# Two of a group's 32 units of maxima by ScalarE's copies and a tree on GpSimd

## The chip, the cores and the metric

One core of a Trainium2 chip. The metric is the device time of one execution in microseconds (us), median over runs; lower is better. TensorE is called PE here, VectorE DVE, ScalarE ACT, GpSimd POOL, and SyncE SP, as in the profile.

## The reference, cut to what matters

The input is 2048 tokens of width 128, in 16 heads of 8. Four layers follow each other: a causal attention, a block with a full attention and a mixture of experts, a linear attention, and the same block (same weights) again. The change touches the full attention, which so runs twice:

```python
def _L0_ffn_ref(x, ln1_g, ln1_b, Wqkv, bqkv, Wo, bo, ...):
    ...
    scores = jnp.einsum('bqhd,bkhd->bhqk', q, k) / jnp.sqrt(jnp.float32(dh))
    attn = jax.nn.softmax(scores, axis=-1)
    ctx = jnp.einsum('bhqk,bkhd->bqhd', attn, v).reshape(b, s, d)
    x = x + ctx @ Wo + bo
    ...
```

## The kernel before

`attention(causal, tag)` builds all three softmax attentions. Queries and keys are split in bf16 parts that lie under one another in 48 rows of a half of the array's 64-row halves (two heads of a pair side by side in `QT` and `KT`), so one matmul of 48 rows gives the float32 score. The work goes in 16 **groups**: four chunks of 512 queries by four quads of heads. In a full attention a group has 16 **steps**, one for each tile of 128 keys, 256 steps in all.

A step of the main path, in the order in which PE takes it: four matmuls of transposed scores, 128 keys x 512 queries each, one for each head (`pe_scores`, L837, called S0 to S3 below); then the four value products of the step before (`pe_values`, L850, eight instructions, called V below). ACT takes the exponential of each score bank (`act_exp`, L947, E0 to E3). The scores go round three banks of PSUM (4, 5 and 7; a fourth joins only in the attention's last steps), in the order in which `next_entry` deals them out; `bank_free` makes PE wait until ACT has drained the bank's entry before.

The exponential needs each query's maximum first. It goes in by three rows that are put under the queries in `QT` (rows 48 to 50), so the maxima of group i must be there before its first step. They are made in **units**: a unit is 128 queries by 512 keys of two heads (a pair), two matmuls of 48 rows into two banks of their own (`pe_unit`, L817) and one reduction by DVE of 128x1024 straight from PSUM (`dve_unit`, L889), double buffered over four banks. A group has 4 tiles of queries x 2 pairs x 4 parts of the keys = 32 units. The planner `attention_schedule` spreads them over the steps so that group i's units end before step start[i] - 3; in a full attention that makes two in each step, and PE sends their four matmuls between the S0 to S3 of the step (first unit's halves behind S0 and S1, second unit's behind S2 and S3).

Around a group's border come, in steps counted from its start: at 12 the last units of the next group, after which DVE takes the maximum over the four parts (`dve_maxima`, L896) and POOL splits its negative into three bf16 parts by four small instructions (`pool_minus`, L908 to L914); at 14 the job "rows" ahead of S0: four transposes by PE (L860), a copy by ACT (L868), two DMAs by SP (L875) into `QT`; at step 1 of the next group ACT copies the finished accumulator (`act_keep`, L953) ahead of E0; at step 2 the job "ctx", four float32 transposes by PE (L882) and a copy by ACT (L960); at step 4 DVE's reciprocal (L927) and POOL's product (`pool_context`, L935). All engines take their instructions in the written order of the steps.

Of the kernel before, what the change touches and what calls it, by code (L numbers as in the profile page):

```python
# [12 lines left out]
P = 128  # L13
T, D, H, DH = 2048, 128, 16, 8
TILES = T // P
NG = 8
CHUNK = 512
# [23 lines left out]
TERMS = len(Q_PARTS)  # L41
MROW = TERMS * DH
HALF = PAIRS // 2
E1 = DH + 1


def attention_schedule(causal):

    keys = [CT * (b + 1) if causal else TILES for b in range(NQ)]
    groups = [(b, g) for b in range(NQ) for g in range(QUADS)]
    start = [0]
    for b, g in groups:
        start.append(start[-1] + keys[b])
    steps = [(i, kt) for i, (b, g) in enumerate(groups) for kt in range(keys[b])]
    units, made = [], [0.0]
    for i, (b, g) in enumerate(groups):
        shapes = []
        for tt in range(CT):  # L60
            seen = (CT * b + tt + 1) * P if causal else T
            for part in range(-(-seen // UNIT)):
                width = min(UNIT, seen - UNIT * part)
                for pair in range(2):
                    shapes.append((i, tt, pair, part, width, causal and UNIT * part + width == seen))
        units += sorted(shapes, key=lambda u: u[3]) if i == 0 else shapes
        for u in units[len(made) - 1:]:
            made.append(made[-1] + 0.115 + 2 * u[4] / 960)

    due = [(start[i] - GAP, made[max(k for k, u in enumerate(units) if u[0] == i) + 1]) for i in range(len(groups))]  # L70
    begin = -keys[0] - GAP
    at, corner = [], (begin, 0.0)
    while len(at) < len(units):
        rate, to = max(((w - corner[1]) / (t - corner[0]), (t, w)) for t, w in due if t > corner[0])
        while len(at) < len(units) and made[len(at) + 1] <= to[1] + 1e-9:
            at.append(min(to[0] - 1, math.floor(corner[0] + (made[len(at)] - corner[1]) / rate + 1e-6)))
        corner = to

    assert all(at[k] < start[u[0]] - GAP for k, u in enumerate(units))
    tail = at[-1] + 1  # L80


    early = [[(w, pair, c) for pair in range(2) for w in range(2 if c == 0 else 1)]
             for c in range(1 if causal else CHUNKS)]
    later = [(w, pair, c) for pair in range(2, PAIRS if causal else HALF) for c in range(len(early)) for w in range(2 if c == 0 else 1)]
    rate = 2 if causal else 1
    sched = []
    for st in range(begin, len(steps) + 5):
        e = {"units": [k for k in range(len(units)) if at[k] == st], "jobs": []}
        if st < 0:  # L90
            e["jobs"] += [("spread", j) for j in later[rate * (st - begin):rate * (st - begin + 1)]]
        for i, (b, g) in enumerate(groups):
            if st == start[i] - 2:
                e["jobs"].append(("rows", i))
            if st == start[i + 1] + 2:
                e["jobs"].append(("ctx", i))
        sched.append((st, e))

    hand = {}
    for k, op in enumerate((("keep", 0), ("out", 0), ("keep", 1), ("out", 1), ("turn", 0), ("keep", 2), ("out", 2), ("turn", 1), None, None,  # L100
                            ("turn", 2))):
        hand[tail + 1 + k] = op or ("", 0)
    return keys, groups, start, steps, units, early, sched, hand, tail


def build(nc, x, a_wq, a_wk, a_wv, a_wo, l_wqkv, l_bqkv, l_wo, l_bo, ln1_g, ln1_b, f_wqkv, f_bqkv,
# [404 lines left out]

    def attention(causal, tag=None):
        s = phase_sems("attention", (*(f"spread{n}" for n in range(3)), "st", "mv", "ve", "rstd", "xh", "turned", "xt", "qk", "a0", "r1", "a1", "a2k", "a2q", "vp", "vt", "u",
                                     "filled", "drained", "score", "max", "part", "minus", "rows", "pv", "kept", "rcp", "done", "masked", "bv", "bvo", "bo", "uve", "ur",
                                     *(f"g_{n}" for n in HAND), *(f"h_{n}" for n in HAND)))
        keys, groups, start, steps, units, early, sched, hand, tail = attention_schedule(causal)
        n_steps, n_groups = len(steps), len(groups)

        ready = tag == "first"
# [246 lines left out]

        def pool_residual(pool):

            pool.tensor_scalar(VE[:, :], var, 1e-5, None, ALU.add).then_inc(s["uve"], 1)
            pool.wait_ge(s["uve"], 1)  # L770
            if ready:
                pool.wait_ge(s["g_xh"], CT)
            else:
                pool.wait_ge(s["xh"], TILES)
            pool.tensor_tensor(RSTD[:, :], VE[:, :], MHALF[:, :], ALU.pow).then_inc(s["ur"], 1)
            pool.wait_ge(s["ur"], 1)
            for i in range(TILES):
                pool.tensor_scalar(U[:, i * P:(i + 1) * P], X[:, i * P:(i + 1) * P], MV[:, 2 * i:2 * i + 1], RSTD[:, i:i + 1],
                                   ALU.subtract, ALU.mult).then_inc(s["u"], 1)
            pool.wait_ge(s["u"], TILES)  # L780
            u = U[:, :].rearrange("p (t d) -> p t d", d=D)
            pool.wait_ge(s["bo"], 1)
            pool.tensor_tensor(u, u, BO.unsqueeze(1).to_broadcast([P, TILES, D]), ALU.add).then_inc(s["u"], 1)
# [8 lines left out]

        spread_seen, drained_seen = set(), [0]

        def pe_unit(pe, u, heads=(1, 0)):
            i, tt, pair, part, width, diagonal = units[u]
            b, g = groups[i]
            if heads[0] == 1:
                if u >= 2:
                    pe.wait_ge(s["max"], u - 1)  # L800
                for w, c in ((0, part), (1, b)):
                    mine = (w, 2 * g + pair, c)
                    if ("spread", mine) in place:
                        if place["spread", mine] >= drained_seen[0]:
                            drained_seen[0] = place["spread", mine] + 1
                            pe.wait_ge(s["drained"], drained_seen[0])
                    elif batch_of(*mine) not in spread_seen:
                        spread_seen.add(batch_of(*mine))
                        pe.wait_ge(s[f"spread{batch_of(*mine)}"], n_batch[batch_of(*mine)])
                if diagonal and u < 8:  # L810
                    pe.wait_ge(s_half, 16 * 8)
            for h in heads:
                r, f = half(h), half(h, MROW)
                q = qt_[f, 2 * g + pair, CHUNK * b + P * tt:CHUNK * b + P * tt + P]
                k = kt_[f, 2 * g + pair, UNIT * part:UNIT * part + width]
                dst = MB[u % 2][:, CHUNK * h:CHUNK * h + width]
                ins = pe.matmul(dst, q, k, start=True, stop=not diagonal)  # L817
                if diagonal:
                    for m in range(2):
                        ins = pe.matmul(dst[:, width - P:width], ID2[r, P * m:P * m + P], MQK2[r, P * m:P * m + P],  # L820
                                        start=False, stop=m == 1)
            if heads[-1] == 0:
                ins.then_inc(s["score"], 1)
# [67 lines left out]
        def dve_maxima(dve, i, u_end):  # L891
            b, g = groups[i]
            dve.wait_ge(s["max"], u_end)
            if i:
                dve.wait_ge(s["minus"], i)
            dve.tensor_reduce(NM[:, 0:16].rearrange("p (t h) -> p t h", h=QUAD), mx_[:, i % 2, :, :, 0:parts[b]], AX.X, ALU.max,  # L896
                              negate=True).then_inc(s["part"], 1)
# [66 lines left out]
        with nc.Block() as block:  # L964
# [21 lines left out]
            def _(pool):  # L986
# [14 lines left out]
                else:  # L1001
                    pool_residual(pool)
                for st, e in sched:
                    if st in masks:
                        pool_mask(pool, st)
                    if st - 4 in start[1:]:
# [8 lines left out]
            def _(dve):  # L1015
# [39 lines left out]
                for st, e in sched:  # L1055
# [12 lines left out]
                        after.dve_turn(dve, op[1], op[1])  # L1068
                    elif op and op[0] == "out":
                        if not causal:  # L1070
                            dve.wait_ge(s["u"], TILES + 1)
                        after.dve_out(dve, op[1], op[1])
                        after.dve_norm(dve, op[1], op[1])

            @block.scalar
            def _(act):
# [36 lines left out]
                for st, e in sched:  # L1113
                    if st - 1 in start[1:]:
                        act_keep(act, start.index(st - 1) - 1)
                    for kind, i in e["jobs"]:
                        if kind == "spread":
                            act_spread(act, i)
                        elif kind == "rows":
                            act_rows(act, i)  # L1120
                        else:
# [6 lines left out]
            def _(pe):  # L1128
# [47 lines left out]
                for st, e in sched:  # L1176
                    own = list(e["units"])
                    for kind, i in e["jobs"]:
                        if st < 0 and own:
                            pe_unit(pe, own.pop(0))  # L1180
                        if kind == "spread":
                            pe_spread(pe, i)
                        elif kind == "rows":
                            pe_rows(pe, i)
                        else:
# [544 lines left out]
```

## Time and profile before

| | |
|---|---|
| time, median of 3 runs | 2270.51 us (2268.51 to 2279.1) |
| the profiled execution: time | 2269.9 us |
| its span, first to last instruction | 2268.2 us |
| DVE / ACT / POOL busy over the span | 80% / 72% / 14% |
| the two full attentions' steps | about 540 to 1166 us, and 1493 to 2118 us of the span |

A row of a timeline begins with the start in us from the span's start and the duration of the merged instructions; in brackets stands the idle time of the engine before them and what ended it. PEld is PE's weight load.

### The profile page before, as it was taken

How to read it: one execution, taken by the hardware profiler on the slowest of the kernel's cores; microseconds unless marked ns; L12 is line 12 of the kernel's file. 1: busy time of each engine (PE TensorE's matmuls, PEld its weight loads, DVE VectorE, ACT ScalarE, POOL GpSimd, SP SyncE). 2: the span in 40 equal slices, each digit the busy share in tenths (PEclk: the TensorE clock that was granted, in tenths of full speed). 3: DMA queues.
4: the chain of work that ended last, by engine and by line, in shares of the span. 5: the costliest groups of instructions: out<-in, count | busy, mean ns of one | idle time of the engine just before them, and what ended most of it. 6: DMA issues, size and time to landing. Idle time of an engine off the chain costs nothing. (4 is left out here: it accounts for less than half of the span.)

```text
span 2268.2 us, 37104 instructions
## 1 busy us (share of the span) xinstructions
PE 2029.7 (89%) x13815; PEld 684.6 (30%) x13815; DVE 1816.5 (80%) x2255; ACT 1635.5 (72%) x3314; POOL 309.1 (14%) x559
## 2 busy tenths in 40 slices
PE   7878999977999999999988868689999999999886
PEld 3322222231222222222236744312222222222375
DVE  6778899739999999999823478699999999997333
ACT  5667888873888888888863432558888888888633
POOL 2211111132000000000012243500000000000122
PEclk9889999997999999999988979879999999999889
DMA  4310000003000000000011100140000000001011
GB/s 101 75 25 2 2 1 2 1 10 61 11 1 1 2 1 1 1 1 1 2 42 53 41 1 1 23 55 3 1 1 1 1 1 1 1 1 39 5 57 55
DMA packets 42230, 39.04 MB, mean 17 GB/s; under 512 B 6085, under 2 KB 34850, under 8 KB 42066
## 3 DMA queue, kind: packets, MB, share of 16 engines
q1 hardware_dynamic: 40018, 32.63, 7.0%
q0 software_dynamic: 2048, 4.20, 0.6%
q8 instruction: 105, 1.72, 0.3%
q14 instruction: 59, 0.48, 0.1%
HBM read 14.52 MB, written 7.86 MB: 10 GB/s over the span
## 5 line engine op out<-in xcount | busy, mean ns | idle before, releaser
L889 DVE TENSOR_REDUCE MX<-PS 128x2 f32<-128x1024 f32 (+2 forms) x1344 | 1526.8, 1180 | 108.8 <-PE PS L817 71.8
L947 ACT ACTIVATE AR<-PS 128x512 f32<-128x512 f32 (+2 forms) x2688 | 1349.7, 589 | 210.0 <-PE PS L837 208.3
L817 PE MATMUL PS<-KT,QT 48*128 48x512 bf16 (+3 forms) x2688 | 845.0, 386 | 64.7 <-DVE MX L889 53.7
L837 PE MATMUL PS<-QT,KT 51*128 51x512 bf16 (+2 forms) x2688 | 801.1, 379 | 44.6 <-ACT AR L947 11.4
L850 PE MATMUL PS<-AR,V 128*9 128x512 f32 (+3 forms) x5376 | 689.0, 585 | 3.2 <-ACT AR L947 2.2
L837 PEld LDWEIGHTS PS<-QT,KT 51*128 51x128 bf16 x2688 | 203.0, 94 | 778.6 <-ACT AR L947 645.8
L817 PEld LDWEIGHTS PS<-KT,QT 48*128 48x128 bf16 x2688 | 187.9, 94 | 310.2 <-DVE MX L889 288.8
L850 PEld LDWEIGHTS PS<-AR,V 128*9 128x9 f32 x5376 | 80.1, 88 | 161.7 <-issue 135.7
L908 POOL CAST MP<-NM 128x16 bf16<-128x16 f32 x48 | 9.5, 198 | 744.2 <-DVE NM L896 744.2
L935 POOL TENSOR_TENSOR XH<-AR,RC 128x128 f32<-128x128 f32 x48 | 19.5, 406 | 606.6 <-PE PS L837 480.6
L1498 ACT ACTIVATE AR<-PS,AR 128x128 f32<-128x128 f32 x192 | 54.4, 372 | 41.3 <-PE PS L1550 41.3
L920 POOL TENSOR_SCALAR_AFFINE_SELECT AR<-AR 128x512 f32<-128x512 f32 x64 | 40.6, 634 | 225.0 <-ACT AR L947 224.8
L868 ACT COPY AR<-PS 12x512 bf16<-12x512 bf16 x48 | 27.6, 575 | 51.0 <-PE PS L860 50.9
L1550 PE MATMUL PS<-AR 128*128 (+1 forms) x384 | 53.5, 284 | 5.9 <-DVE AR L1435 3.9
L960 ACT COPY AR<-PS 128x512 f32<-128x512 f32 x48 | 28.1, 586 | 42.2 <-PE PS L882 42.2
L1435 DVE COPY AR<-QT 128x512 f32 x48 | 20.6, 428 | 46.5 <-PE PS L1550 45.0
L1667 ACT COPY AR<-PS 128x512 f32<-128x512 f32 (+1 forms) x48 | 21.4, 481 | 46.3 <-PE PS L1658 39.3
L820 PE MATMUL PS<-MQK,ID 64*128 64x128 bf16 x512 | 52.4, 223 | 0.0
L927 DVE RECIPROCAL RC<-AR 128x16 f32<-128x16 f32 x48 | 11.7, 244 | 47.9 <-ACT AR L960 47.9
L1558 PE MATMUL PS<-AR 128*128 128x128 f32 x384 | 50.1, 275 | 0.0
L1550 PEld LDWEIGHTS PS<-AR 128*128 128x128 f32 x384 | 46.2, 191 | 11.9 <-issue 8.8
L1341 POOL DMA_INDIRECT AR<-slot_out_dram,AR x32 | 30.5, 954 | 134.8 <-DMA slot_out_dram<-AR 125.6
(206 smaller groups left out, 1380.5 us busy)
## 6 DMA issues: line engine op xcount, KB each, us to landing
KT<-AR SPq DMA_DIRECT2D x36, 128.0 KB
QT<-AR SPq DMA_DIRECT2D x48, 96.0 KB
QT<-in_L_ffn_W_dram SPq DMA_DIRECT2D x2, 2048.0 KB, 8.3
AR<-slot_in_dram SPq DMA_DIRECT2D x12, 256.0 KB, 4.3
slot_out_dram<-AR SPq DMA_DIRECT2D x48, 64.0 KB, 1.5
W2S<-in_L_ffn_W_dram SPq DMA_DIRECT2D x8, 256.0 KB, 4.9
slot_in_dram<-AR SPq DMA_DIRECT2D x1, 1536.0 KB, 7.3
QT<-AR SPq DMA_DIRECT2D x96, 6.0 KB
```

What stands on the lines that cost most here:

```text
L817: ins = pe.matmul(dst, q, k, start=True, stop=not diagonal)
L820: ins = pe.matmul(dst[:, width - P:width], ID2[r, P * m:P * m + P], MQK2[r, P * m:P * m + P], start=False, stop=m == 1)
L837: pe.matmul(dst[:, lo:CHUNK], k, q, start=True, stop=True).then_inc(s["filled"], 1)
L850: ins = pe.matmul(ACC[32 * h:32 * h + E1, lo:CHUNK], v1_[:, kt, QUAD * g + h, :], pr[:, h, lo:CHUNK], start=kt == 0, stop=kt == keys[b] - 1)
L889: dve.tensor_reduce(mx_[:, i % 2, tt, 2 * pair:2 * pair + 2, part], src, AX.X, ALU.max).then_inc(s["max"], 1)
L920: pool.affine_select(out=seen, in_=seen, compare_op=ALU.is_ge, fill=0.0, base=0, pattern=[[0, QUAD], [1, P]], channel_multiplier=-1).then_ ...
L947: act.activation(dst, bank(bank_of[n])[:, lo:CHUNK], ACT.Exp, scale=SCALE).then_inc(s["drained"], 1)
L960: act.copy(CN[i % 2], bank(bank_of[n])).then_inc(s["drained"], 1)
L1341: pool.indirect_dma_start(out=YG[:, P * t:P * t + P], out_offset=None, in_=ys, in_offset=bass.IndirectOffsetOnAxis(ap=IDX[:, t:t + 1], axi ...
L1498: ins = act.activation(HTS[i][:, P * f:P * f + P], HB[i][:, P * f:P * f + P], ACT.Gelu, bias=B1C[i][:, f:f + 1])
L1550: ins = pe.matmul(HB[i][:, P * f:P * f + P], W1C[i][:, P * f:P * f + P], XTS[:, bass.ds(j * P, P)], start=True, stop=True)
L1558: ins = pe.matmul(YB[i][:, 0:D], HTS[i][:, P * f:P * f + P], W2C[i][:, P * f:P * f + P], start=f == 0, stop=f == FC - 1)
```

## The change

For each group but the first, up to two units, those of the last tile of queries and the last part of the keys, for pair 1 and pair 0, leave the list of units. Each becomes a **side**: two jobs, one for each head (half), in two steps one after the other. A half is one matmul of 48 rows by PE into a bank of the score rotation, ahead of S0, and one copy by ACT of 128x512 from there into a buffer in SBUF, ahead of E0. The pair 1 sides lie at steps 4 and 5 of the group before, those of pair 0 at steps 13 and 14 of the group before that, which is 3 and 2 ahead of the previous group's start; the one that would lie before step 0 is left out, so an attention has 15 + 14 = 29 sides, 58 halves. Two steps after a side's start in its list POOL takes the maximum by a tree of 9 levels: at each, max(a - b, 0) + b of two halves of the buffer, as three instructions with a wait between (27 in all, from 128x512 elements down to 128x2); the last writes the place in `MX` that DVE's reduction wrote. `dve_maxima` waits for the trees of its group too. The semaphores `uve` and `ur` are folded into `u`. The causal attention has no sides.

```diff
+    units, made, sides = [], [0.0], []
     for i, (b, g) in enumerate(groups):
+        if i and not causal:
+            for pair in range(2):
+                st = start[i - 1] + (SIDE_STEP if pair else -GAP)
+                if st >= 0:
+                    sides.append((st, (i, CT - 1, pair, PARTS - 1)))
...
+                    if (i, tt, pair, part) in [side for st, side in sides]:
+                        continue
...
+        for k, (at_step, side) in enumerate(sides):
+            if st in (at_step, at_step + 1):
+                e["jobs"].append(("side", (k, st - at_step)))
...
+        def pe_side(pe, job):
+            k, h = job
+            i, tt, pair, part = sides[k][1]
...
+            bank_free(pe, n)
+            pe_spread_done(pe, 2 * g + pair, part, b)
...
+            pe.matmul(bank(bank_of[n]), q, keys_of, start=True, stop=True).then_inc(s["filled"], 1)
+
+        def act_side(act, job):
...
+            act.wait_ge(s["filled"], n + 1)
+            if k >= 2 and h == 0:
+                act.wait_ge(s["tree"], 3 * LEVELS * (k - 1))
+            act.copy(SIDE[k % 2][:, h, :], bank(bank_of[n])).then_inc(s["drained"], 1)
+
+        def pool_side(pool, k):
...
+            pool.wait_ge(s["drained"], place["side", (k, 1)] + 1)
+            for level in range(LEVELS):
+                n = UNIT >> (level + 1)
+                if level:
+                    pool.wait_ge(s["tree"], 3 * (LEVELS * k + level))
+                pool.tensor_tensor(now[:, :, 0:n], now[:, :, 0:n], now[:, :, n:2 * n], ALU.subtract).then_inc(s["tree"], 1)
+                pool.wait_ge(s["tree"], 3 * (LEVELS * k + level) + 1)
+                pool.tensor_scalar(now[:, :, 0:n], now[:, :, 0:n], 0.0, None, ALU.max).then_inc(s["tree"], 1)
+                pool.wait_ge(s["tree"], 3 * (LEVELS * k + level) + 2)
+                dst = now[:, :, 0:n] if n > 1 else mx_[:, i % 2, tt, 2 * pair:2 * pair + 2, part:part + 1]
+                pool.tensor_tensor(dst, now[:, :, 0:n], now[:, :, n:2 * n], ALU.add).then_inc(s["tree"], 1)
...
+            if sides and i:
+                dve.wait_ge(s["tree"], 3 * LEVELS * sum(1 for st, side in sides if side[0] <= i))
...
+                    for k, (at_step, side) in enumerate(sides):
+                        if st == at_step + 2:
+                            pool_side(pool, k)
```

## Rows read from the trace of the kernel before

**Rows 1.** The page: the span, and each engine's busy time, share and instructions.
```profile
span 2268.2 us, 37104 instructions
PE 2029.7 (89%) x13815; PEld 684.6 (30%) x13815; DVE 1816.5 (80%) x2255; ACT 1635.5 (72%) x3314; POOL 309.1 (14%) x559
```

**Rows 2.** Windows, one group: PE, PEld, DVE, ACT, POOL busy (instructions), clock, DMA.
```profile
618.08:657.38 39.30, 38.40 (x265) 8.80 (x264) 37.87 (x35) 34.46 (x68) 1.24 (x5) 1.00 0.01 2
```

**Rows 3.** Timeline of DVE in a group: reductions that waited, and the unbroken run.
```profile
631.08 2.36 DVE L889 TENSOR_REDUCE MX<-PS 128x2 f32<-128x1024 f32 x2 [0.80 <-PE PS L817]
...
636.05 21.29 DVE L889 TENSOR_REDUCE MX<-PS 128x2 f32<-128x1024 f32 x18
```

**Rows 4.** Timeline, a step with two units, and the S0 of five steps later.
```profile
1109.16 0.09 PEld L837 LDWEIGHTS PS<-QT,KT 51*128 51x128 bf16 x1 [0.86 <-ACT AR L947]
...
1109.59 2.06 ACT L947 ACTIVATE AR<-PS 128x512 f32<-128x512 f32 x4 [0.31 <-PE PS L837]
1109.88 0.09 PEld L817 LDWEIGHTS PS<-KT,QT 48*128 48x128 bf16 x1 [0.39 <-DVE MX L889]
...
1110.24 0.09 PEld L837 LDWEIGHTS PS<-QT,KT 51*128 51x128 bf16 x1 [0.27 <-ACT AR L947]
...
1110.56 1.05 PE L850 MATMUL PS<-AR,V 128*9 128x512 f32 x8
...
1121.03 0.09 PEld L837 LDWEIGHTS PS<-QT,KT 51*128 51x128 bf16 x1 [0.86 <-ACT AR L947]
```

**Rows 5.** Timeline, the first step behind the last unit: no unit in it.
```profile
1128.16 0.60 PE L837 MATMUL PS<-QT,KT 51*128 51x512 bf16 x3
1128.58 2.06 ACT L947 ACTIVATE AR<-PS 128x512 f32<-128x512 f32 x4 [0.31 <-PE PS L837]
...
1129.24 0.39 PE L837 MATMUL PS<-QT,KT 51*128 51x512 bf16 x1 [0.47 <-ACT AR L947]
...
1129.55 1.05 PE L850 MATMUL PS<-AR,V 128*9 128x512 f32 x8
```

**Rows 6.** Timeline around the jobs rows, keep and ctx of one group.
```profile
1649.58 0.22 POOL L910 TENSOR_TENSOR NM<-NM,MP 128x16 f32<-128x16 f32 x1
1649.72 1.04 PE L850 MATMUL PS<-AR,V 128*9 128x512 f32 x8
1649.86 0.20 POOL L912 CAST MP<-NM 128x16 bf16<-128x16 f32 x1
...
1650.58 0.39 PE L860 MATMUL PS<-IDB,MP 128*12 128x128 bf16 x4
...
1651.00 0.57 ACT L868 COPY AR<-PS 12x512 bf16<-12x512 bf16 x1 [0.19 <-PE PS L860]
...
1651.49 2.01 ACT L947 ACTIVATE AR<-PS 128x512 f32<-128x512 f32 x4
...
1658.17 0.39 PE L837 MATMUL PS<-QT,KT 51*128 51x512 bf16 x1
...
1658.30 0.59 ACT L953 COPY AR<-PS 128x512 f32<-128x512 f32 x1
...
1658.79 2.07 ACT L947 ACTIVATE AR<-PS 128x512 f32<-128x512 f32 x4
...
1660.74 0.66 PE L882 MATMUL PS<-IDF,AR 128*128 128x128 f32 x4
...
1661.91 0.60 ACT L947 ACTIVATE AR<-PS 128x512 f32<-128x512 f32 x1
```

**Rows 7.** Groups of instructions by form on POOL: busy us, mean ns, idle before.
```profile
L920 POOL TENSOR_SCALAR_AFFINE_SELECT AR<-AR 128x512 f32<-128x512 f32 x64 | 40.6, 634 | 225.0 <-ACT AR L947 224.8
...
L778 POOL TENSOR_SCALAR U<-X,MV,RSTD 128x128 f32<-128x128 f32 x32 | 24.9, 789 | 0.2
...
L1334 POOL TENSOR_TENSOR X<-X,U 128x2048 f32<-128x2048 f32 x2 | 9.0, 4505 | 1.6 <-DVE XH L482 1.6
...
L473 POOL TENSOR_SCALAR VE<-MV 128x4 f32<-128x4 f32 x8 | 1.8, 228 | 48.9 <-DVE MV L464 48.9
```

More of the change, by code:

```diff
@@ L43 @@
 HALF = PAIRS // 2
+SIDE_STEP = 4
 E1 = DH + 1
@@ L56, in attention_schedule @@
     steps = [(i, kt) for i, (b, g) in enumerate(groups) for kt in range(keys[b])]
-    units, made = [], [0.0]
+    units, made, sides = [], [0.0], []
     for i, (b, g) in enumerate(groups):
+        if i and not causal:
[3 more added lines that the diff above has]
+                    sides.append((st, (i, CT - 1, pair, PARTS - 1)))
         shapes = []
@@ L102, in attention_schedule @@
         hand[tail + 1 + k] = op or ("", 0)
-    return keys, groups, start, steps, units, early, sched, hand, tail
+    return keys, groups, start, steps, units, sides, early, sched, hand, tail
 def build(nc, x, a_wq, a_wk, a_wv, a_wo, l_wqkv, l_bqkv, l_wo, l_bo, ln1_g, ln1_b, f_wqkv, f_bqkv,
@@ L513, in attention @@
         s = phase_sems("attention", (*(f"spread{n}" for n in range(3)), "st", "mv", "ve", "rstd", "xh", "turned", "xt", "qk", "a0", "r1", "a1", "a2k", "a2q", "vp", "vt", "u",
-                                     "filled", "drained", "score", "max", "part", "minus", "rows", "pv", "kept", "rcp", "done", "masked", "bv", "bvo", "bo", "uve", "ur",
+                                     "filled", "drained", "score", "max", "part", "minus", "rows", "pv", "kept", "rcp", "done", "masked", "bv", "bvo", "bo", "tree",
                                      *(f"g_{n}" for n in HAND), *(f"h_{n}" for n in HAND)))
-        keys, groups, start, steps, units, early, sched, hand, tail = attention_schedule(causal)
+        keys, groups, start, steps, units, sides, early, sched, hand, tail = attention_schedule(causal)
         n_steps, n_groups = len(steps), len(groups)
@@ L767, in pool_residual @@
         def pool_residual(pool):
-            pool.tensor_scalar(VE[:, :], var, 1e-5, None, ALU.add).then_inc(s["uve"], 1)
-            pool.wait_ge(s["uve"], 1)
+            pool.tensor_scalar(VE[:, :], var, 1e-5, None, ALU.add).then_inc(s["u"], 1)
+            pool.wait_ge(s["u"], 1)
             if ready:
@@ L774, in pool_residual @@
                 pool.wait_ge(s["xh"], TILES)
-            pool.tensor_tensor(RSTD[:, :], VE[:, :], MHALF[:, :], ALU.pow).then_inc(s["ur"], 1)
-            pool.wait_ge(s["ur"], 1)
+            pool.tensor_tensor(RSTD[:, :], VE[:, :], MHALF[:, :], ALU.pow).then_inc(s["u"], 1)
+            pool.wait_ge(s["u"], 2)
             for i in range(TILES):
@@ L779, in pool_residual @@
                                    ALU.subtract, ALU.mult).then_inc(s["u"], 1)
-            pool.wait_ge(s["u"], TILES)
+            pool.wait_ge(s["u"], TILES + 2)
             u = U[:, :].rearrange("p (t d) -> p t d", d=D)
@@ L793, in attention, with pe_spread_done @@
         spread_seen, drained_seen = set(), [0]
+        def pe_spread_done(pe, j, keys_chunk, queries_chunk):
+            for w, c in ((0, keys_chunk), (1, queries_chunk)):
+                if ("spread", (w, j, c)) in place:
+                    if place["spread", (w, j, c)] >= drained_seen[0]:
+                        drained_seen[0] = place["spread", (w, j, c)] + 1
+                        pe.wait_ge(s["drained"], drained_seen[0])
+                elif batch_of(w, j, c) not in spread_seen:
+                    spread_seen.add(batch_of(w, j, c))
+                    pe.wait_ge(s[f"spread{batch_of(w, j, c)}"], n_batch[batch_of(w, j, c)])
@@ new lines, in attention @@
+        SIDE = [arena(16384 + 2 * UNIT * i, 2 * UNIT).rearrange("p (h k) -> p h k", h=2) for i in range(2)]
+        LEVELS = UNIT.bit_length() - 1
+        def pe_side(pe, job):
+            k, h = job
+            i, tt, pair, part = sides[k][1]
+            b, g = groups[i]
+            n = place["side", job]
+            bank_free(pe, n)
+            pe_spread_done(pe, 2 * g + pair, part, b)
+            q = qt_[half(h, MROW), 2 * g + pair, CHUNK * b + P * tt:CHUNK * b + P * tt + P]
+            keys_of = kt_[half(h, MROW), 2 * g + pair, UNIT * part:UNIT * part + UNIT]
+            pe.matmul(bank(bank_of[n]), q, keys_of, start=True, stop=True).then_inc(s["filled"], 1)
@@ new lines, in act_side @@
+        def act_side(act, job):
+            k, h = job
+            n = place["side", job]
+            act.wait_ge(s["filled"], n + 1)
[3 more added lines that the diff above has]
+        def pool_side(pool, k):
+            i, tt, pair, part = sides[k][1]
+            now = SIDE[k % 2]
+            pool.wait_ge(s["drained"], place["side", (k, 1)] + 1)
[9 more added lines that the diff above has]
+                pool.tensor_tensor(dst, now[:, :, 0:n], now[:, :, n:2 * n], ALU.add).then_inc(s["tree"], 1)
@@ L800, in pe_unit @@
                     pe.wait_ge(s["max"], u - 1)
[L801 to L809, printed above, removed]
+                pe_spread_done(pe, 2 * g + pair, part, b)
                 if diagonal and u < 8:
@@ L1070, in _ @@
                         if not causal:
-                            dve.wait_ge(s["u"], TILES + 1)
+                            dve.wait_ge(s["u"], TILES + 3)
                         after.dve_out(dve, op[1], op[1])
@@ L1118, in _ @@
                             act_spread(act, i)
+                        elif kind == "side":
+                            act_side(act, i)
                         elif kind == "rows":
@@ L1182, in _ @@
                             pe_spread(pe, i)
+                        elif kind == "side":
+                            pe_side(pe, i)
                         elif kind == "rows":
```

## The prediction

> **What bounds the kernel now.** I began with the page's busy shares [rows 1]. They are averages over attentions and other layers, so they only say that DVE, ACT and PE are all candidates. Then I took one whole group of the first full attention by windows [rows 2]: it lasts 39.30 us, and in it DVE is busy 37.87 us (96%), ACT 34.46 us (88%), POOL 1.24 us (3%). By that view alone DVE is the bound and POOL idle. The third view is DVE's own timeline [rows 3]: reductions follow each other for 21.29 us without a gap (18 of them, 1.183 us each), but in each group DVE also stands idle for 0.80 us in one place (and for 0.16 and 0.18 us in two more) waiting for PE. So something else has a say.
>
> The view that decides is the timeline of one step [rows 4]. S0 is sent at 1109.16; its bank is full and E0 starts at 1109.59 (0.43 later); S3, which must go into the bank that E0 drains, is released by ACT at 1110.24 (0.65 later: an exponential of about 0.59 and 0.06 of signalling); V, behind it on PE, starts at 1110.56 (0.32 later). The S0 five steps on is sent at 1121.03, so a step is 2.374 us, and what is left for V before the next S0 is 0.97. The chain 0.43 + 0.65 + 0.32 + 0.97 = 2.37 closes on itself: S0 waits for V, V for S3, S3 for E0, E0 for S0. Nothing of DVE is in it. DVE's two reductions take 2 x 1.183 = 2.366 us, by chance almost the same, and they do hold a matmul of a unit back until 1109.88 [rows 4], but PE stands at S3 until 1110.24 anyway, 0.36 us later, of which that matmul itself needs about 0.21.
>
> The proof that the trace offers is the step that has no unit [rows 5]: S0 at 1128.16, E0 at 1128.58, S3 at 1129.24 released by ACT, V at 1129.55. These are 0.42, 0.66 and 0.31, the same as with two units; with V's 0.97 it is 2.36 us, the same step. Taking both units away from a step did not shorten it.
>
> The rest of a group I account for by its jobs [rows 6]. 16 x 2.374 = 37.98 us. In the step of "rows", E0 starts at 1651.49, while the old V, at 1649.72, would have let S0 go at 1650.69 and E0 at 1651.12: 0.37, by the whole step about 0.35. In the step of keep, E0 starts 0.62 behind S0 (1658.17 to 1658.79) where 0.42 is usual: 0.20. In the step of ctx, E0 starts 1.17 behind the end of V (1660.74 to 1661.91): 0.75. The sum is 37.98 + 1.30 = 39.28, against 39.30 in [rows 2]. So the whole group is explained by the PE and ACT chain, with no stall left for DVE.
>
> **The change, part by part.** *Removed:* 29 units in each full attention, 58 reductions by DVE in all, 58 x 1.183 = 68.6 us of DVE, and 116 matmuls of 48 rows of L817 on PE. DVE's part is worth nothing by [rows 5], since the chain stays at 2.37 us; its upper bound as a gain is the 68.6 us. PE's part lies in PE's wait for ACT ahead of S3 and is worth nothing for the same reason. What hides all of it is that chain; if the chain were shorter than 2.366 us, DVE would be next.
>
> *Added on PE and ACT:* 116 halves. The side's matmul goes where S0 went, at the step's start t0. It is full at t0 + 0.42, ACT starts the copy there (it finished E3 of the step before at about t0 + 0.11, so it's free), and E0 can start behind the copy. A copy of 128x512 from PSUM holds ACT for 0.49 before the next instruction starts: 1658.30 to 1658.79 [rows 6]. E0 so starts at t0 + 0.91 instead of t0 + 0.42; S0, sent up to 0.21 later, is full by t0 + 0.64 and doesn't count. (0.21 is the distance of two matmuls of one half of the array: three in 0.60 where one takes 0.39 [rows 5], the middle one being of the other half.) S3, V and the next S0 all move by the same 0.49, as E0 is in the chain. Bounds: below, 0.20, what keep costs, whose copy starts before S0 is full and uses ACT's idle time; a gain is excluded, for the half removes nothing from the chain. Above, 0.49 + 0.21 = 0.70, if matmul and copy both came in series. I take 0.49, because the copy can't start before its matmul is full.
>
> *In step 14* the second half of a pair 0 side meets "rows". Before, the transposes began 0.11 ahead of t0, their copy at t0 + 0.31 and E0 at t0 + 0.80 [rows 6]. Now ACT copies the side at t0 + 0.42, the rows at 0.91, and E0 starts at 1.40: 0.60 more. The DMAs of the rows leave 0.60 later, and the step ends 0.60 later too, so their margin to S0 of the next group stays.
>
> Per attention: 44 halves x 0.49 + 14 x 0.60 = 21.6 + 8.4 = 30.0 us; for two, **60.0 us**.
>
> *Added on POOL:* 58 trees. A tree has 9 levels; its three instructions of a level see 512, 256, ... 2 elements a row, 1022 in all. Subtraction and addition: 0.22 us at 16 elements [rows 6] and 4.505 at 2048 [rows 7] make 0.19 + 2.11 ns an element, so 9 x 0.19 + 2.16 = 3.9 us, twice 7.7. The clipping has no row of its own. Fixed part 0.23 (the form with 4 elements); per element 0.80 ns by the affine select (634 - 228 over 508), or 4.5 ns by L778 (789 - 228 over 124), which has two operations and two operands that vary by row [rows 7]: 2.9 or 6.7 us. Between instructions that wait on each other lies about 0.07 (1649.58 + 0.22 to 1649.86 [rows 6]), 27 times 1.9. A tree is 12.5 to 16.3 us; I take 13, as the clip, with one constant, is nearer to the select.
>
> At this place the Trainium skill can be asked (GPSIMD Engine Reference, section 4.1): elementwise work belongs on VectorE, since GpSimd is about two times slower with two inputs, while with one input it runs roughly at line rate; at the 1.2 GHz of its table that would be 0.83 ns an element. By that page the tree is 12.5 us, by L778's row 16.3; both stay below what follows, so the choice moves nothing.
>
> *Is the tree hidden?* Counted from a group's start in the new pace, the copy of the pair 1 side's second half ends at 5 x 2.374 + 0.96 (keep, ctx) + 0.49 + 1.0 = 14.3 us. `dve_maxima` of the next group comes at 13 x 2.374 + 0.96 + 0.98 + 0.7 = 33.5. Pair 0's tree begins 4.7 us before the group's start and ends at about 8, or 12 at the high price, ahead of the other and not much behind `pool_context`'s place at step 4, which nobody needs soon. So a tree may take 19 us before it holds DVE, then POOL's four small instructions, PE's transposes and everything behind them on PE. It costs nothing at 13, with 6 us to spare, and at 16.3 with 3. If the cover were gone each us above 19 would cost about a us in each of 30 groups (15 in each attention).
>
> *Moved or folded:* waits on `u` and the new wait of ACT for an older tree (two sides back, a whole group) cost nothing. PE's wait for the spreads is the same as the unit had.
>
> **The sum.** The profiled execution's 2269.9 us (span 2268.2) + 60.0 = 2329.9. The median of the runs shown is 0.6 above it, so I say 2331 us, 2.7% slower. About 0.5% (11 us) is what a measurement of this kernel tells from no change.
>
> **The rivals.**
> *A, faster: DVE is the bound.* If [rows 2] is read as it stands, each unit taken away saves 1.183 us and ACT's copies go into its idle 12% (4.8 us a group, against 4 x 0.49 = 2.0). That gives 2270.5 - 68.6 = 2202 us. It decides if a step with one unit becomes shorter than 2.37. The gapless reductions and the wait on DVE [rows 3, 4] speak for it, the step without units [rows 5] and the 0.80 us of idle DVE [rows 3] against. Chance 0.09.
> The Trainium skill (Perfetto Trace Analysis, Identifying the Most-Contended Engine) goes by that reading: the engine with the highest occupancy is to be optimised first.
> *B, no change:* the gain and the added copies cancel, 2260 to 2281 us. That needs about half of A's gain, which nothing shows. 0.04.
> *C, partly hidden:* each half costs near keep's 0.20: 116 x 0.20 = 23, so 2294 us. For it speaks only that ACT has 0.31 us idle in each step; against, that this idle time lies before the side's matmul is full. 0.09.
> *D, POOL late:* trees of 21 us, say, end 2 us late in each group: 30 x 2 = 60 on top, or 120 if the two trees of a group push each other: 2391 to 2451 us. It takes a clip or a wait far dearer than both rows. 0.10.
> *The forecast:* 0.68, with a range of its own from 2315 to 2350 us (0.40 to 0.70 a half).
>
> **The range** is 2293 to 2352 us: from all halves at 0.20 to all at 0.70 (2270.5 + 81), which leaves out A, B and D and a little of the others. Faster 0.09, same 0.04, slower 0.87.
>
> **What would show it.** In the new profile: steps with one unit or two still 2.37 us apart; a step with a half 2.86 apart, with E0 directly behind the copy; a group of 39.30 + 3 x 0.49 + 0.60 = 41.4 us; DVE's share of it down to 35.5 us with 3 us and more of gaps whose releaser is PE; a tree 12.5 to 16.3 us long and over before `dve_maxima`. It would be wrong if steps with one unit were shorter (A), if the copy started earlier than 0.42 behind t0 (C), or if `dve_maxima` were released by POOL (D).

## The result

| | before | changed |
|---|---|---|
| time, median | 2270.51 us | 2331.51 us (2328.89 to 2335.24) |
| ratio, 95% interval | | 1.0264 (1.0238 to 1.0291), slower |
| span of the profiled execution | 2268.2 us | 2327.2 us |

The forecast was 2331 us. The three runs of the changed kernel spread over 6.4 us. That their median lies within 0.5 us of the forecast is luck. The page of the changed kernel, as in [rows 1]:

```profile
span 2327.2 us, 38771 instructions
PE 2043.4 (88%) x13806; PEld 691.6 (30%) x13815; DVE 1758.6 (76%) x2197; ACT 1692.1 (73%) x3430; POOL 1015.6 (44%) x2125
```

DVE was busy for 58 us less, and the span grew by 59.0. One group by windows, the answer to [rows 2] (PE, PEld, DVE, ACT, POOL busy, clock, DMA):

```profile
617.17:658.51 41.34, 38.94 (x272) 8.96 (x264) 35.86 (x33) 36.40 (x73) 25.58 (x59) 1.00 0.01 1
```

39.30 became 41.34 us. DVE fell from 96% to 87% of the group and is now idle longer than PE or ACT, while the group got longer. Where it idles, its timeline shows, the answer to [rows 3]:

```profile
637.46 1.23 DVE L942 TENSOR_REDUCE MX<-PS 128x2 f32<-128x1024 f32 x1
640.35 2.36 DVE L942 TENSOR_REDUCE MX<-PS 128x2 f32<-128x1024 f32 x2 [1.66 <-PE PS L870]
643.00 15.47 DVE L942 TENSOR_REDUCE MX<-PS 128x2 f32<-128x1024 f32 x13 [0.29 <-PE PS L870]
658.51 0.22 DVE L951 TENSOR_REDUCE NM<-MX 128x16 f32<-128x64 f32 x1
```

The 1.66 us are the place of the unit that has gone (1.18) and the 0.49 by which this step is longer. L951 is `dve_maxima`. The step with the first half of a pair 1 side, and the beginning of the next, the answer to [rows 4] (S is L890, V L903, E L1002, the side's matmul L831, its copy L839):

```profile
635.62 1.04 PE L903 MATMUL PS<-AR,V 128*9 128x512 f32 x8
636.60 0.39 PE L831 MATMUL PS<-KT,QT 48*128 48x512 bf16 x1
...
637.03 0.59 ACT L839 COPY AR<-PS 128x512 f32<-128x512 f32 x1 [0.31 <-PE PS L831]
...
637.51 2.07 ACT L1002 ACTIVATE AR<-PS 128x512 f32<-128x512 f32 x4
...
638.16 0.09 PEld L890 LDWEIGHTS PS<-QT,KT 51*128 51x128 bf16 x1 [0.41 <-ACT AR L1002]
638.48 0.12 PEld L903 LDWEIGHTS PS<-AR,V 128*9 128x9 f32 x8 [0.23 <-issue]
...
639.46 0.39 PE L831 MATMUL PS<-KT,QT 48*128 48x512 bf16 x1
...
642.32 0.09 PEld L890 LDWEIGHTS PS<-QT,KT 51*128 51x128 bf16 x1 [0.86 <-ACT AR L1002]
...
644.69 0.09 PEld L890 LDWEIGHTS PS<-QT,KT 51*128 51x128 bf16 x1 [0.86 <-ACT AR L1002]
```

The copy starts 0.43 behind the matmul, E0 0.48 behind the copy, S3 0.65 behind E0, V 0.32 behind S3, the next step 0.98 behind V: 636.60 to 639.46 is 2.86 us. A step without a half stays at 2.37: 642.32 and 644.69 are the S0 of two steps that follow each other, with two units in each. In the step of the job "rows" (its transposes are L913, their copy L921):

```profile
660.82 1.04 PE L903 MATMUL PS<-AR,V 128*9 128x512 f32 x8
...
661.80 0.39 PE L831 MATMUL PS<-KT,QT 48*128 48x512 bf16 x1
662.12 0.39 PE L913 MATMUL PS<-IDB,MP 128*12 128x128 bf16 x4
662.23 0.59 ACT L839 COPY AR<-PS 128x512 f32<-128x512 f32 x1 [0.31 <-PE PS L831]
...
662.71 0.57 ACT L921 COPY AR<-PS 12x512 bf16<-12x512 bf16 x1
...
663.19 1.06 ACT L1002 ACTIVATE AR<-PS 128x512 f32<-128x512 f32 x2
```

E0 (663.19) comes 1.39 behind the step's start and 2.37 behind the V before it; in the kernel before, V to E0 was 1.77 (1649.72 to 1651.49 [rows 6]), so this step grew by 0.60. A group's growth of 2.04 us is that 0.60 and 0.48 for each of the three other halves. POOL's tree, its first and last levels:

```profile
640.55 1.27 POOL L849 TENSOR_TENSOR AR<-AR 128x512 f32<-128x512 f32 x1 [2.64 <-ACT AR L839]
641.90 1.49 POOL L851 TENSOR_SCALAR AR<-AR 128x512 f32<-128x512 f32 x1
643.47 1.28 POOL L854 TENSOR_TENSOR AR<-AR 128x512 f32<-128x512 f32 x1
...
654.37 0.22 POOL L851 TENSOR_SCALAR AR<-AR 128x2 f32<-128x2 f32 x1
654.68 0.20 POOL L854 TENSOR_TENSOR MX<-AR 128x2 f32<-128x2 f32 x1
658.80 0.20 POOL L963 CAST MP<-NM 128x16 bf16<-128x16 f32 x1 [3.92 <-DVE NM L951]
```

It takes 14.3 us (640.55 to 654.88). Behind it POOL waits 3.92 us for DVE's maxima, which DVE takes at 658.51, so the tree was in time by 3.6 us.

### The profile page after: what moved, and what is told of

It reads as the page before. It is cut to its first block and busy times, and to the rows that moved or that the text cites. A ratio compares the mean times of both kernels' runs of the same rounds, so it can differ in the third digit from the quotient of the medians.

```text
span 2327.2 us, 38771 instructions
## 1 busy us (share of the span) xinstructions
PE 2043.4 (88%) x13806; PEld 691.6 (30%) x13815; DVE 1758.6 (76%) x2197; ACT 1692.1 (73%) x3430; POOL 1015.6 (44%) x2125
## 5 line engine op out<-in xcount | busy, mean ns | idle before, releaser
L942 DVE TENSOR_REDUCE MX<-PS 128x2 f32<-128x1024 f32 (+2 forms) x1286 | 1463.9, 1181 | 220.8 <-PE PS L870 183.7
L1002 ACT ACTIVATE AR<-PS 128x512 f32<-128x512 f32 (+2 forms) x2688 | 1350.0, 590 | 182.1 <-PE PS L890 180.4
L890 PE MATMUL PS<-QT,KT 51*128 51x512 bf16 (+2 forms) x2688 | 811.3, 378 | 89.3 <-ACT AR L1002 26.4
L870 PE MATMUL PS<-KT,QT 48*128 48x512 bf16 (+2 forms) x2572 | 806.6, 386 | 65.1 <-DVE MX L942 53.9
L903 PE MATMUL PS<-AR,V 128*9 128x512 f32 (+3 forms) x5376 | 687.7, 584 | 3.2 <-ACT AR L1002 2.2
L890 PEld LDWEIGHTS PS<-QT,KT 51*128 51x128 bf16 x2688 | 210.7, 94 | 796.8 <-ACT AR L1002 604.0
L849 POOL TENSOR_TENSOR AR<-AR 128x512 f32<-128x512 f32 x522 | 223.7, 429 | 235.2 <-ACT AR L839 198.8
L851 POOL TENSOR_SCALAR AR<-AR 128x512 f32<-128x512 f32 x522 | 257.2, 493 | 45.7
L854 POOL TENSOR_TENSOR AR<-AR 128x512 f32<-128x512 f32 x464 | 213.1, 459 | 38.6
L903 PEld LDWEIGHTS PS<-AR,V 128*9 128x9 f32 x5376 | 80.0, 88 | 161.6 <-issue 135.9
L839 ACT COPY AR<-PS 128x512 f32<-128x512 f32 x116 | 68.0, 586 | 35.5 <-PE PS L831 26.4
L921 ACT COPY AR<-PS 12x512 bf16<-12x512 bf16 x48 | 27.5, 572 | 45.1 <-PE PS L913 45.1
L1015 ACT COPY AR<-PS 128x512 f32<-128x512 f32 x48 | 28.1, 586 | 42.1 <-PE PS L935 42.1
```

Source lines behind the costliest of these rows:

```text
L839: act.copy(SIDE[k % 2][:, h, :], bank(bank_of[n])).then_inc(s["drained"], 1)
L849: pool.tensor_tensor(now[:, :, 0:n], now[:, :, 0:n], now[:, :, n:2 * n], ALU.subtract).then_inc(s["tree"], 1)
L851: pool.tensor_scalar(now[:, :, 0:n], now[:, :, 0:n], 0.0, None, ALU.max).then_inc(s["tree"], 1)
L854: pool.tensor_tensor(dst, now[:, :, 0:n], now[:, :, n:2 * n], ALU.add).then_inc(s["tree"], 1)
L890: pe.matmul(dst[:, lo:CHUNK], k, q, start=True, stop=True).then_inc(s["filled"], 1)
L903: ins = pe.matmul(ACC[32 * h:32 * h + E1, lo:CHUNK], v1_[:, kt, QUAD * g + h, :], pr[:, h, lo:CHUNK], start=kt == 0, stop=kt == keys[b] - 1)
```

## The experiments

The times of before beside these runs were 2270.2 to 2271.3 us.

**The units alone.** The changed kernel without its sides:

```diff
-            if st in (at_step, at_step + 1):
+            if False:
```
(and `pool_side` and the wait for the tree left out alike). The maxima of the 29 units of each full attention are not computed.

> The changed kernel with the 29 units of each full attention left out of the list and no side jobs in their place: their maxima are not computed at all. Theory (the chain of PE and ACT, S0 - E0 - S3 - V, bounds every step): 58 reductions less are worth nothing, 2270 us, groups of 39.3 us. Rival A (DVE bounds, ACT's copies ate its gain): 2270.5 - 68.6 = 2202 us.

Measured: 2270.95 us, ratio 1.0002 (0.999 to 1.0014). The 58 reductions and 116 matmuls are worth nothing, within some 3 us either way by the interval. A step with one unit, and the S0 behind it:

```profile
633.28 0.39 PE L890 MATMUL PS<-QT,KT 51*128 51x512 bf16 x1
...
634.02 1.17 DVE L942 TENSOR_REDUCE MX<-PS 128x2 f32<-128x1024 f32 x1
...
634.67 1.05 PE L903 MATMUL PS<-AR,V 128*9 128x512 f32 x8
635.65 0.39 PE L890 MATMUL PS<-QT,KT 51*128 51x512 bf16 x1
...
636.33 4.73 DVE L942 TENSOR_REDUCE MX<-PS 128x2 f32<-128x1024 f32 x4 [1.14 <-PE PS L870]
```

S0 to S0 is 2.37 us, with one reduction in it and DVE idle for 1.14 us behind. Rival A falls.

**The tree.** The changed kernel with `LEVELS = 1` and `n = 1`: POOL does the last level only.

> The changed kernel with POOL's tree cut to its last level, three instructions on 128x2 elements (so these maxima are not those of the unit); matmuls and copies stay. Theory (the trees of 14.3 us are hidden and disturb nobody): 2331 us, as with the whole tree. Rival (POOL's 26 us a group slow DVE or ACT at their ports, or hold the maxima): back towards 2270 us.

Measured: 2328.64 us, ratio 1.0256 (1.0239 to 1.0273), and the profiled span is 2327.2 us, that of the whole tree. POOL's 26 us a group hinder nobody; rival D falls too.

**The copy.** The same matmuls and trees, with ACT's copies cut to 8 elements a row:

```diff
-            act.copy(SIDE[k % 2][:, h, :], bank(bank_of[n])).then_inc(s["drained"], 1)
+            act.copy(SIDE[k % 2][:, h, 0:8], bank(bank_of[n])[:, 0:8]).then_inc(s["drained"], 1)
```

> The changed kernel with each of the 116 copies of ACT cut from 128x512 to 128x8 (the rest of the buffer keeps what it held, so these maxima are not those of the unit); matmuls and trees stay. Theory (the copy's 0.49 us ahead of E0 is the cost): a half now costs between 0.1 us (the short copy) and 0.21 us (the side's matmul ahead of S0), so 116 x 0.16 = 19 us, 2289 us, between 2280 and 2296. Rival (the matmul and its bank in the rotation are the cost): near 2331 us.

Measured: 2296.57 us, ratio 1.0114 (1.0093 to 1.0136). Of the 61 us some 35 go with the copy's length; 26 stay with the matmul and its bank. In this trace they are 0.21 us for a first half (its matmul and S0 use the same half of the array) and 0.07 for a second. A group grew by 0.93 us, so step 14 holds about 0.44: the rows' transposes began 0.11 ahead of t0 before (1650.58 [rows 6]) and begin 0.32 behind it with a side's matmul ahead of them (661.80 to 662.12 in the rows above). I had left that out, and the result is 8 us above my 2289 and just outside my 2280 to 2296.

**The dose.** Sides for pair 1 alone (`for pair in (1,)`).

> The changed kernel with the sides of pair 1 alone: 30 sides, 60 halves instead of 116, none of them in the step of the rows. Theory (each half 0.49 us in series): 60 x 0.49 = 29 us, 2300 us. Rival (a fixed cost of the new way, or trees that hinder each other): nearer to 2331 or to 2270 us than to their middle.

Measured: 2298.35 us, ratio 1.0121 (1.0101 to 1.0142): 27 us for 60 halves, 0.45 each. One of its groups, from one `dve_maxima` to the next, takes 40.26 us (616.63 to 656.89), 0.96 more than before for two halves.

**V in another place, first try.** If V in series makes the step long, it should help to send it while PE waits for E0. In the kernel before:

```diff
+                        if st and not causal:
+                            pe_values(pe, st - 1)
                         pe_scores(pe, st, 3)
                         if second is not None:
                             pe_unit(pe, second, (0,))
-                        if st:
+                        if st and causal:
                             pe_values(pe, st - 1)
```

> The kernel before with PE's value products of the step before sent ahead of S3 instead of behind it, in the full attentions. Theory (V in series with E0 and S3 makes the step 2.37 us; ahead of S3 it runs while PE would wait for E0): the chain falls under DVE's 2.366 us a step, so DVE becomes the bound, a group takes 32 x 1.183 + 0.46 = 38.3 us and some loss at the border instead of 39.3; 30 groups x 0.8 = 24 to 34 us less, about 2242 us. Rival (DVE bounds the steps already, its gaps are other waits): 2265 to 2271 us.

Measured: 2553.12 us, ratio 1.1248 (1.1229 to 1.1266). My expectation failed, by a mechanism that I had made myself: V now stands between the two halves of the second unit.

```profile
702.39 0.39 PE L817 MATMUL PS<-KT,QT 48*128 48x512 bf16 x1 [0.28 <-DVE MX L889]
...
702.71 1.04 PE L850 MATMUL PS<-AR,V 128*9 128x512 f32 x8
...
703.69 0.60 PE L817 MATMUL PS<-KT,QT 48*128 48x512 bf16 x2
...
704.15 1.23 DVE L889 TENSOR_REDUCE MX<-PS 128x2 f32<-128x1024 f32 x1 [0.68 <-PE PS L817]
...
705.43 0.39 PE L817 MATMUL PS<-KT,QT 48*128 48x512 bf16 x1 [0.28 <-DVE MX L889]
```

First half at 702.39, V, second half at 703.69, reduction 704.15 to 705.38, next first half at 705.43: a closed chain with DVE in it, 3.04 us. So this run says nothing on where V should stand.

**V in another place, second try.** V between S2 and S3, the second unit whole behind S3:

```diff
                         pe_scores(pe, st, 2)
-                        if second is not None:
+                        if causal and second is not None:
                             pe_unit(pe, second, (1,))
+                        if st and not causal:
+                            pe_values(pe, st - 1)
                         pe_scores(pe, st, 3)
                         if second is not None:
-                            pe_unit(pe, second, (0,))
+                            pe_unit(pe, second, (0,) if causal else (1, 0))
...
```

> The kernel before; in the full attentions PE sends V between S2 and S3, and both halves of the second unit behind S3, so that neither S3's wait for E0 nor a unit's two halves have V in series. Theory: PE and ACT alone could then do a step in about 2.1 us (V 0.97, S3 to a full bank 0.42, E3 and its signal 0.66), DVE's 2.366 us bounds instead, a group falls from 39.3 to about 38.4 us, 30 x 0.9 = 27 us less, 2243 us (2238 to 2262). Rival (DVE bounds already, or the order has nothing to do with it): 2266 to 2275 us. If V still meets a wait in its new place, slower than before, as in the run before this one (2553).

> The changed kernel with the same new order. Theory: with the chain of PE and ACT out of the way DVE's 30 units a group count, 30 x 1.183 + 0.46 = 36.0 us, and ACT's 64 exponentials and 7 copies at 0.49 make 34.8 us; a group of 36 to 38 us instead of 41.3, about 4.3 x 30 = 130 us less than 2331, 2201 us (2180 to 2250), below both kernels. Rival (the sides cost by themselves, whatever the order): 60 us above the same order without sides.

Measured: 2288.5 us, ratio 1.0076 (1.0051 to 1.0102), and with the sides 2331.51 us, 1.0257 (1.0231 to 1.0282). Both expectations (2243 and 2201) failed. The first kernel's rows show why:

```profile
704.18 0.39 PE L837 MATMUL PS<-QT,KT 51*128 51x512 bf16 x1
...
704.60 2.06 ACT L947 ACTIVATE AR<-PS 128x512 f32<-128x512 f32 x4 [0.31 <-PE PS L837]
...
705.25 0.09 PEld L837 LDWEIGHTS PS<-QT,KT 51*128 51x128 bf16 x1 [0.27 <-ACT AR L947]
...
705.57 1.05 PE L850 MATMUL PS<-AR,V 128*9 128x512 f32 x8
706.55 0.09 PEld L837 LDWEIGHTS PS<-QT,KT 51*128 51x128 bf16 x1 [0.86 <-ACT AR L947]
```

S3 at 704.18, E3 at 704.60, then S2 of the next step at 705.25, released by ACT, V at 705.57, S3 at 706.55: the same 0.42 + 0.65 + 0.32 + 0.98, one place along. Three banks and four entries between two V: the last entry ahead of V always has the bank of the first one behind the V before, wherever V is put.

The steps are thus as long as before, and the 18 us more lie at the groups' borders. From one `dve_maxima` to the next a group takes 39.89 us instead of 39.30:

```profile
618.27 0.22 DVE L896 TENSOR_REDUCE NM<-MX 128x16 f32<-128x64 f32 x1
...
658.16 0.22 DVE L896 TENSOR_REDUCE NM<-MX 128x16 f32<-128x64 f32 x1
```

Nearly all of it is in the step of "rows", V to V 3.30 us (657.64 to 660.94) where it was 2.72 (658.08 to 660.80 in the kernel before): the transposes wait for POOL's split, and V no longer stands ahead of them to cover the wait. With the sides that step is 3.30 us too (623.09 to 626.39 in that run), so there the half adds nothing, while the other steps with a half are 2.85 us. The sides cost 43 us in this order and 61 in the old one; that the two changed kernels end at the same 2331.51 us is chance.

**The banks.** That can be tried. Leaving out half the units (their maxima are not computed) leaves DVE one reduction a step; then, in the second kernel, one of the freed banks joins the scores.

```diff
-                for pair in range(2):
+                for pair in range(2 if causal or i == 0 else 1):
                     shapes.append(...)
```
and for the second kernel also
```diff
-            if st == tail + 1:
+            if st == (tail + 1 if causal else 1):
                 last_in[3] = -1
...
+                if not causal and i:
+                    pe.wait_ge(s["max"], u)
...
-                dst = MB[u % 2][:, CHUNK * h:CHUNK * h + width]
+                dst = MB[u % 2 if causal or i == 0 else 0][:, CHUNK * h:CHUNK * h + width]
...
```

> The kernel before without the units of pair 1 from the second group on in the full attentions (240 of 512 in each; their maxima are not computed), so DVE has one reduction a step, 1.18 us. It is the control of the next run. Theory (a closed chain of PE and ACT makes the step): 2.37 us a step still; only the start, where units run alone, gets shorter by some us: 2260 to 2271 us. Rival (DVE bounds): hundreds of us less, steps at ACT's 2.0 us, about 2110 us.

> The run before this one, with the two banks of PSUM that the missing units free: one joins the three of the scores from step 1 on, units are single buffered. Revised theory, after the moved V did not help (e5): between two V lie four entries of the rotation, and with three banks the last entry ahead of V always waits for ACT to drain the first one behind the V before, wherever V is put. With four banks it waits for an exponential that was done before V, the chain opens, and ACT's four exponentials (2.0 us) bound: 480 steps x 0.33 = 160 us less than the control, about 2110 us (2100 to 2150). Rival (another wait of about 2.37 us, V's own length or the row that starts a step): as the control.

Measured: the control 2275.5 us, ratio 1.0022 (1.0003 to 1.0041); with the fourth bank 2082.34 us, 0.9151 (0.9116 to 0.9186). The control is 4.5 us above my 2260 to 2271, with its ten runs between 2267.6 and 2288.7 us; no gain at the start shows, and why stays open. The fourth bank gives 193 us against the control where I had expected 160, so 2082 lies below my 2100 to 2150: a step falls by 0.41 us, not by 0.33. With DVE busy about half of the time the step is still 2.37 us; with one bank more it is 1.96, which is four times the 0.49 that ACT needs for one exponential. The two kernels differ in that bank, and in that the units of the second have one buffer of two banks instead of two. S0 to S0, first the control, then the kernel with the fourth bank:

```profile
701.74 0.39 PE L837 MATMUL PS<-QT,KT 51*128 51x512 bf16 x1
...
704.11 0.39 PE L837 MATMUL PS<-QT,KT 51*128 51x512 bf16 x1
```
```profile
702.04 0.39 PE L839 MATMUL PS<-QT,KT 51*128 51x512 bf16 x1
...
704.00 0.39 PE L839 MATMUL PS<-QT,KT 51*128 51x512 bf16 x1
```

Windows of 40 us, in the same order:

```profile
640.00:680.00 40.00, 35.78 (x240) 7.44 (x232) 20.34 (x19) 35.20 (x69) 1.24 (x5) 1.00 0.00 1
```
```profile
640.00:680.00 40.00, 39.82 (x288) 9.16 (x280) 24.70 (x24) 40.00 (x83) 1.67 (x7) 1.00 0.00 1
```

ACT goes from 35.20 to 40.00 us busy, with no gap left.

**The place of the side.** The half's matmul behind S3 and its copy behind E3:

```diff
+                        for kind, i in e["late"]:
+                            pe_side(pe, i)
                         if st:
                             pe_values(pe, st - 1)
```

> The changed kernel with each half's matmul behind S3 and its copy behind E3, instead of ahead of S0 and E0, in the same steps. First theory, as the prediction had it (the copy costs because it stands ahead of E0): no wait of E0 any more, so little cost, near 2280 us. Revised theory (a fifth entry between two V adds one instruction of ACT, 0.49 us, to the chain, wherever it stands): still 2.86 us for a step with a half, only the meeting with the rows gets cheaper by 0.13 x 28 = 4 us: 2327 us.

Measured: 2325.08 us, ratio 1.0236 (1.0207 to 1.0266). The first theory, that a half costs because it holds E0 back, would have given 2280; the revised one gave 2327. The side's weights are loaded only when E1 has drained its bank, and V follows:

```profile
642.05 0.09 PEld L892 LDWEIGHTS PS<-QT,KT 51*128 51x128 bf16 x1 [0.86 <-ACT AR L1004]
642.48 2.06 ACT L1004 ACTIVATE AR<-PS 128x512 f32<-128x512 f32 x4 [0.31 <-PE PS L892]
...
643.62 0.09 PEld L833 LDWEIGHTS PS<-KT,QT 48*128 48x128 bf16 x1 [0.39 <-ACT AR L1004]
...
644.91 0.09 PEld L892 LDWEIGHTS PS<-QT,KT 51*128 51x128 bf16 x1 [0.86 <-ACT AR L1004]
```

S0 to S0 2.86 us, the copy no longer ahead of E0. With five entries between two V the last one waits for the second one's bank instead of the first one's, so one more instruction of ACT, 0.49 us, is in the chain.

## Why the prediction was right, and where a step was not

- *The chain of PE and ACT bounds a step, DVE does not.* Right: the units alone are worth 0.02%, and the step with one unit is 2.37 us. DVE at 96% gave nothing, since a wait through three banks closed a chain of nearly the same length. The prediction's first reading of [rows 2] passed over PE, busy for 38.40 of the 39.30 us (98%), more than DVE. The Trainium skill (Perfetto Trace Analysis, Identifying the Most-Contended Engine) has the engine with the highest occupancy optimised first, and judges TensorE not by its matmuls' busy time but by its MFU and its weight loads, which are 22% of this group (8.80 of 39.30 us). Going by occupancy and weight loads the rule would have named DVE, and the runs did not bear it out.
- *0.49 us a half.* Right in size, 2.86 us for the step. Its reason was only half of the matter: the prediction has the half cost what it does because its copy stands ahead of E0 and behind its own matmul. At the step's end it costs as much (2.86 us for the step, 2325 us in all). What counts is the number of entries between two V against the number of banks.
- *Step 14.* 0.60 forecast, 0.60 measured from V to E0.
- *The sum.* 60.0 us forecast, the span grew by 59.0, as a half takes 0.48 to 0.49.
- *The tree.* The term of the clip was mis-sized: 0.80 ns an element taken, while its rows went from 0.225 us at 4 elements to 1.487 at 512, 2.48 ns an element; the tree was 14.3 us, not 13, inside the bounds of 12.5 and 16.3 and without effect. The time that a tree may take was too long as well: 19 us forecast, 18.0 from the tree's start to `dve_maxima` (640.55 to 658.51), because the maxima come 0.43 us ahead of step 13 and not 0.7 behind its start. That leaves 3.6 us to spare. The Trainium skill (GPSIMD Engine Reference, section 4.1) says that GpSimd runs roughly at line rate with one input; the clip's 2.48 ns an element is three times the 0.83 that the prediction worked out from it.
- *What was worth doing instead* stays open. The fourth bank was only had by leaving out work. With all units four banks are theirs, one is V's, and by an estimate from 2 x 1.183 DVE's 2.366 us a step would be the next bound in any case. A side that ACT copies out of the units' own banks, which adds no entry to the rotation, wasn't tried.

## What to carry to other kernels

Before an engine is relieved because its busy share is high, look for a step in which it has less to do: if that step is as long as the others, the relief is worth nothing. Where one engine fills banks and another drains them, with a long instruction of the first in between, count entries between two such instructions against banks: one entry too many closes a chain. Moving the long instruction did not open it here, a bank more did, and one entry more added a whole instruction of the draining engine, wherever it stood. Work that is moved to an engine with idle time is free only if that idle time isn't a wait in such a chain; ACT had 12% idle here and still each copy cost 0.48 to 0.49 us, the full distance between two instructions of ACT.

## What the runs showed of the hardware

A clip with one constant on POOL took 1.49 us on 128x512 float32, longer than a subtraction of two inputs of the same size (1.27 us). And POOL with 25.6 us of work in a group of 41.3 left DVE's reductions from PSUM as they were: one of 128x1024 took 1.221 us in the mean with the whole tree, the same with the tree of one level, and 1.218 in the kernel before.
